# Layer 1's products later in a step, three PSUM slots and a split gather in the prologue

## The chip, the cores and the metric

One core of a Trainium2 chip. The metric is device time of the whole program in microseconds, from one launch; several runs are timed, and one execution is profiled.

## The reference

A DLRM tower: embeddings of 24 fields are looked up, a compressed interaction network (CIN) of three layers runs on them, and a small MLP follows. B = 1024 samples, F = 24 fields, D = 16, each layer 64 wide.

```python
e = jnp.stack([tbl_f[ids[:, f]] for f in range(24)], axis=1)       # (1024, 24, 16)
Xk = X0 = e
for W in (W0, W1, W2):                                             # (F * H_prev, 64) each
    Wr = W.reshape(F, Xk.shape[1], 64)
    Xk = jnp.einsum('bfd,bhd,fho->bod', X0, Xk, Wr)
    outs.append(Xk.sum(axis=2))
z = jnp.concatenate(outs, axis=1)                                  # (1024, 192)
h = jnp.concatenate([z, dense_ctx], axis=1)
h = relu(h @ W_top1 + b_top1); h = relu(h @ W_top2 + b_top2); y = h @ W_top3
```

All inputs and results are float32.

## The kernel before, in words

The samples are cut into 8 tiles of 128. For a tile, x0 is held as 2048 columns (16 depths of 128 samples) in two halves h of 1024.

**Getting x0.** POOL gathers a tile's 24 fields by 24 indirect DMAs (L367), a tile at a time; the gather of tile t waits until tile t-2 has been split, since it goes into the same buffer. DVE splits a tile into three bf16 parts (`split`, L291 to L297, four instructions). PE transposes them in two rounds, ("xt", 0) and ("xt", 1); ACT copies each to `x0parts`. From there PE "spreads" rows of x0 into PSUM with matmuls by a selector (`spread_x0`, L567). There are two PSUM slots for it, `spread0` and `spread1`, each as large as one half.

**Layer 1** of a tile is six products of 120 x 1024 on DVE (three chunks c in each half), in the code ("L1", c, 0, h). One factor is `common`, a spread that ACT copies to SBUF. The other is, in the prologue, a spread that is read from PSUM, and in the steps `turned[c]`: SP stores `common` to DRAM (L332) and loads it back rearranged (L344). PE contracts each product with the weights into x1 (L593). When the three chunks of a half are contracted, ACT copies x1's half (`take_x1`).

**Layer 2** is 24 products of 128 x 1024 (fields in three groups g, units in four groups j, two halves). One factor is a spread in PSUM, which serves the four products of a group; the other is `units`: SP stores x1's half to DRAM (L316) and loads it back four times 512 KB, broadcast (L325). PE contracts them into x2, in `acc2` (two PSUM banks).

**Layer 3** is done by PE in "side" rounds (x2t, gram, z3, x0t) through the PSUM bank `misc`, which ACT empties after each.

**Order.** A prologue does split, transposes and layer 1 for tile 0. Then 8 steps run: step i has the 24 layer-2 products of tile i and, but for the last, the six layer-1 products of tile i + 1, so 30 places. `Plan` says at which places the layer-1 products stand (first argument), after which places ACT copies the two halves of `common`, which PSUM slot each uses, at which place a side round stands, and at which DVE splits a later tile. FIRST is step 0, MIDDLE steps 1 to 5, BEFORE_LAST step 6, FINAL step 7. Every engine runs through the places in order. PE contracts a product three places (LAG) after its own; ACT takes x1's half three places after its last chunk. Six `pairs` buffers hold products between DVE and PE, so that a product waits for the contraction six before. x1's second half is summed over the depth at place 4 of the next step.

SP issues all transfers in one fixed order, and waits in it: for tile t the store and loads of `turned` for h = 0, then for h = 1 (each load waits until the product that last read `turned[c]` is done), then the store and loads of `units` for h = 0 and for h = 1.

After the steps the MLP runs from tile 7's last rounds on.

Of the kernel before, what the change touches and what calls it, by code (L numbers as in the profile page):

```python
# [32 lines left out]
ALU = mybir.AluOpType  # L33
# [3 lines left out]
P = 128  # L37
B, F, D = 1024, 24, 16
# [3 lines left out]
BLK = 512  # L42
# [66 lines left out]
SIDE_FIRST = {6: ("xt", 0), 8: ("xt", 1), 22: ("x0t", 0)}  # L109
SIDE_LAST = {n: s for n, s in SIDE.items() if s[0] != "xt"}  # L110
MIDDLE = Plan((12, 14, 16, 21, 23, 26), (4, 8), (0, 1), SIDE, {20: 2})
FIRST = Plan((17, 19, 21, 24, 25, 26), (10, 13), (1, 0), SIDE_FIRST, {4: 1, 24: 2})
BEFORE_LAST = Plan((12, 14, 16, 21, 23, 26), (4, 8), (0, 1), SIDE)
# [4 lines left out]
SUM_AT = 4  # L118

# [12 lines left out]
def build_tower(nc, ids, tables, w0a, w0b, w1, w2, wt1a, wt1b, bt1, wt2, bt2, wt3, dense_t, sel_in,  # L132
                mask_in, ident_in, out):
    with ExitStack() as ctx:  # L134
# [3 lines left out]
        def sem(name):  # L138
            return ctx.enter_context(nc.semaphore(name))
# [66 lines left out]
        gathered = [sem(f"gathered{s}") for s in range(2)]  # L206
        split_step = sem("split_step")
# [74 lines left out]

        def split(eng, t, par):

            src = emb[par][:, :].rearrange("p (f d) -> p d f", f=F)
            r = rest[:, :].rearrange("p (d f) -> p d f", f=F)

            eng.wait_ge(gathered[par], (t - par) * (8 * F) + 16 * F)

            after(eng, common_done, 2 * t)  # L290
            eng.tensor_copy(parts[:, :, 0:F], src).then_inc(split_step, 1)  # L291
            eng.wait_ge(split_step, 4 * t + 1)
            eng.tensor_tensor(r, src, parts[:, :, 0:F], ALU.subtract).then_inc(split_step, 1)
            eng.wait_ge(split_step, 4 * t + 2)
            eng.tensor_copy(parts[:, :, F:2 * F], r).then_inc(split_step, 1)  # L295
            eng.wait_ge(split_step, 4 * t + 3)
            eng.tensor_tensor(parts[:, :, 2 * F:3 * F], r, parts[:, :, F:2 * F], ALU.subtract)\  # L297
                .then_inc(split_step, 1)
# [59 lines left out]
        @block.gpsimd  # L358
        def _(pool):
            def gather(t):  # L360

                e3 = emb[t % 2][:, :].rearrange("p (f d) -> p f d", f=F)
                if t >= 2:

                    pool.wait_ge(split_step, 4 * (t - 1))
                for f in range(F):
                    pool.indirect_dma_start(  # L367
                        out=e3[:, f, :], out_offset=None, in_=tables[f],
                        in_offset=bass.IndirectOffsetOnAxis(ap=ids_sb[:, t, f:f + 1], axis=0),
                    ).then_inc(gathered[t % 2], 16)  # L370


            pool.wait_ge(ids_in, 16)
            for t in range(TILES):
                gather(t)

        @block.vector
        def _(dve):
# [25 lines left out]
            split(dve, 0, 0)  # L404

            for n, what in enumerate(L1_ITEMS):

                dve.wait_ge(common_done, what[3] + 1)
                if n == 5:

                    dve.wait_ge(x1_done, 1)

                dve.wait_ge(spread_ready, 2 + n + 1)
                product(n, what, spread[n % 2], 0, n % PAIR_BUFS)
                if n == 5:
                    sum_x1(0, 0)
# [36 lines left out]
        def _(act):  # L453
# [55 lines left out]
            for h in range(2):  # L509
                take_common(h, h, h)  # L510
# [52 lines left out]
        def _(pe):  # L563
            def spread_x0(first, rows, src, h, ring):

                for half in range(2):
                    last = pe.matmul(spread[ring][0:rows, half * BLK:(half + 1) * BLK], sel[:, first:first + rows],  # L567
                                     src[:, cols(h, half)], start=True, stop=True)
                last.then_inc(spread_ready, 1)

            def spread_item(what, x0_next, ring):

                _, c, _, h = what
                spread_x0(SEL_L1 + c * COMMON_ROWS, COMMON_ROWS, x0_next, h, ring)
# [60 lines left out]

            side_round(("xt", 0), 1, -1)
            side_round(("xt", 1), 1, -1)

            pe.wait_ge(misc_free, 2)
            for h in range(2):  # L640
                spread_x0(SEL_COMMON, COMMON_ROWS, x0parts[0], h, h)
            for n, what in enumerate(L1_ITEMS):

                if n < 2:
                    pe.wait_ge(common_done, n + 1)
                else:
                    pe.wait_ge(pairs_done, n - 1)
                spread_item(what, x0parts[0], n % 2)
                if n >= LAG:
                    contract(n - LAG, L1_ITEMS[n - LAG], 0, (n - LAG) % PAIR_BUFS)  # L650
            for n in range(PRO - LAG, PRO):
                contract(n, L1_ITEMS[n], 0, n % PAIR_BUFS)

            def body(i, slot):
# [4 lines left out]
                for n, what in enumerate(items):  # L659
# [9 lines left out]
                    for place, buf, use in uses:  # L669
# [10 lines left out]
                        if use[0] == "common":  # L680
                            if use[1] == 0:

                                pe.wait_ge(misc_free, rounds(i) + last_transpose(i) + 1)
                            spread_x0(SEL_COMMON, COMMON_ROWS, x0parts[1 - slot], use[1], buf)
                        else:
                            spread_x0(SEL_ROWS + use[1] % FIELD_GROUPS * P, P, x0parts[slot], use[1] // FIELD_GROUPS, buf)
# [127 lines left out]
```

## Time and profile before

| | us |
|---|---|
| median of 3 runs | 581.04 (577.13 to 581.82) |
| the profiled execution | 581.14 |
| its span, first to last instruction | 579.3 |
| PE busy | 390.9 (67%) |
| DVE busy | 305.4 (53%) |
| POOL busy | 188.6 (33%) |
| ACT busy | 128.0 (22%) |
| bytes moved by DMA | 64.78 MB, mean 112 GB/s |

Times in the rows are microseconds from the span's start. In a timeline a row is: start, time until the last of its instructions ends, engine, line, operation, written<-read, shape, how many are merged, and in brackets how long the engine was idle before and what ended that; "remote" and "issue" are releasers that the view has no instruction for. SPq is SP issuing a DMA, not the transfer. In the table by windows a row is: the window, its length, then busy us (and instructions) of PE, PE's weight loads, DVE, ACT and POOL, TensorE's granted clock as a share of full, the DMA engines' busy share, and GB/s.

### The profile page before, as it was taken

How to read it: one execution, taken by the hardware profiler on the slowest of the kernel's cores; microseconds unless marked ns; L12 is line 12 of the kernel's file. 1: busy time of each engine (PE TensorE's matmuls, PEld its weight loads, DVE VectorE, ACT ScalarE, POOL GpSimd, SP SyncE). 2: the span in 40 equal slices, each digit the busy share in tenths (PEclk: the TensorE clock that was granted, in tenths of full speed). 3: DMA queues.
4: the chain of work that ended last, by engine and by line, in shares of the span. 5: the costliest groups of instructions: out<-in, count | busy, mean ns of one | idle time of the engine just before them, and what ended most of it. 6: DMA issues, size and time to landing. Idle time of an engine off the chain costs nothing. (4 is left out here: it accounts for less than half of the span.)

```text
span 579.3 us, 6457 instructions
## 1 busy us (share of the span) xinstructions
PE 390.9 (67%) x2436; PEld 145.2 (25%) x2436; DVE 305.4 (53%) x305; ACT 128.0 (22%) x228; POOL 188.6 (33%) x196
## 2 busy tenths in 40 slices
PE   0010234574096459954997399739999899999998
PEld 0010000021021124211422142214234234234455
DVE  1010020383196347943795379536996995999000
ACT  1000100010132012311241224102332332313533
POOL 5777773037407700771077206720000000000000
PEclk9999999579589659986997699759999999999999
DMA  5000000584037743764376337743674784780000
GB/s 162 6 7 7 7 7 3 126 204 113 12 113 188 158 118 105 186 152 117 114 177 159 115 113 169 168 115 110 146 192 129 205 212 146 208 199 3 1 0 1
DMA packets 27204, 64.78 MB, mean 112 GB/s; under 512 B 7247, under 2 KB 10759, under 8 KB 27180
## 3 DMA queue, kind: packets, MB, share of 16 engines
q1 hardware_dynamic: 21036, 62.87, 41.1%
q0 software_dynamic: 6144, 1.59, 3.3%
q8 instruction: 15, 0.25, 0.2%
q14 instruction: 9, 0.07, 0.0%
HBM read 58.06 MB, written 6.38 MB: 111 GB/s over the span
## 5 line engine op out<-in xcount | busy, mean ns | idle before, releaser
L395 DVE TENSOR_TENSOR pairs<-spread,units 128x1024 f32<-128x1024 f32 x192 | 225.3, 1219 | 121.2 <-remote 61.7
L367 POOL DMA_INDIRECT emb<-in_tbl,ids_sb x192 | 188.4, 981 | 192.7 <-DVE parts L297 133.0
L593 PE MATMUL acc<-pairs,w_sb 128*64 128x512 f32 x768 | 210.6, 655 | 6.8 <-DVE pairs L395 5.7
L567 PE MATMUL spread<-x0parts,sel 72*128 72x512 bf16 (+1 forms) x140 | 51.8, 461 | 125.7 <-ACT x2t L455 42.8
L593 PEld LDWEIGHTS acc<-pairs,w_sb 128*64 128x64 f32 x768 | 48.0, 145 | 102.9 <-issue 62.3
L395 DVE TENSOR_TENSOR pairs<-turned,common 120x1024 f32<-120x1024 f32 x42 | 51.1, 1219 | 13.4 <-PE acc L593 7.8
L567 PEld LDWEIGHTS spread<-x0parts,sel 72*128 72x128 bf16 (+1 forms) x140 | 11.9, 125 | 174.7 <-issue 107.2
L593 PE MATMUL acc<-pairs,w 120*64 120x512 f32 x180 | 49.9, 637 | 3.5 <-DVE z L400 2.0
L455 ACT ACTIVATE x<-acc 128x512 f32<-128x512 f32 x31 | 18.6, 599 | 140.8 <-PE acc L593 77.8
L395 DVE TENSOR_TENSOR pairs<-spread,common 120x1024 f32<-120x1024 f32 x6 | 7.4, 1225 | 62.0 <-issue 40.9
L610 PE MATMUL misc<-ident_b,parts 128*72 128x128 bf16 x120 | 10.4, 235 | 40.6 <-DVE parts L295 37.3
L468 ACT ACTIVATE x0diag<-misc,mask 128x384 f32<-128x384 f32 x64 | 31.7, 612 | 17.7 <-PE misc L613 17.7
L455 ACT ACTIVATE common<-spread 120x1024 f32<-120x1024 f32 x16 | 16.4, 1023 | 71.8 <-remote 56.7
L628 PEld LDWEIGHTS misc<-x0diag,x2t 128*64 128x64 f32 x512 | 26.2, 138 | 20.0 <-issue 18.6
L628 PE MATMUL misc<-x0diag,x2t 128*64 128x104 f32 x512 | 28.5, 254 | 0.0
L455 ACT ACTIVATE x0parts<-misc 72x1024 bf16<-72x1024 bf16 x15 | 15.2, 1015 | 47.9 <-PE misc L610 47.9
L455 ACT ACTIVATE gram<-misc 128x416 f32<-128x416 f32 x32 | 16.6, 517 | 40.1 <-PE misc L628 39.3
L455 ACT ACTIVATE x2t<-misc 128x512 f32<-128x512 f32 x16 | 9.5, 596 | 61.6 <-PE misc L618 31.2
L610 PEld LDWEIGHTS misc<-ident_b,parts 128*72 128x72 bf16 x120 | 7.9, 121 | 52.4 <-issue 47.8
L593 PEld LDWEIGHTS acc<-pairs,w 120*64 120x64 f32 x180 | 10.4, 141 | 26.3 <-issue 13.5
L291 DVE CAST parts<-emb 128x384 bf16<-128x384 f32 x8 | 3.8, 475 | 24.7 <-DMA emb<-in_tbl,ids_sb 24.7
L727 PE MATMUL spread<-units,wt_sb 128*128 128x512 f32 (+2 forms) x48 | 14.4, 453 | 0.0
(38 smaller groups left out, 149.9 us busy)
## 6 DMA issues: line engine op xcount, KB each, us to landing
units<-x_dram SPq DMA_DIRECT2D x64, 512.0 KB
turned<-x_dram SPq DMA_DIRECT2D x42, 480.0 KB
x_dram<-x SPq DMA_DIRECT2D x32, 128.0 KB
emb<-in_tbl,ids_sb POOLq DMA_INDIRECT x192
x_dram<-common SPq DMA_DIRECT2D x14, 96.0 KB
x_dram<-common SPq DMA_DIRECT2D x14, 56.0 KB
w_sb<-in_w SPq DMA_DIRECT2D x2, 384.0 KB
wt_sb<-in_wt SPq DMA_DIRECT2D x1, 512.0 KB
```

The lines of the kernel that those rows point to most:

```text
L291: eng.tensor_copy(parts[:, :, 0:F], src).then_inc(split_step, 1)
L367: pool.indirect_dma_start(out=e3[:, f, :], out_offset=None, in_=tables[f], in_offset=bass.IndirectOffsetOnAxis(ap=ids_sb[:, t, f:f + 1], a ...
L395: dve.tensor_tensor(pairs[buf][0:rows, :], source[0:rows, :], other[0:rows, h * HALF:(h + 1) * HALF], ALU.mult).then_inc(pairs_done, 1)
L455: return act.activation(dst, src, ACT.Copy)
L468: last = act.activation(x0diag[:, :, :, b, 0:L2_CHUNKS], x0, ACT.Copy, scale=mask[:, b:b + 1])
L567: last = pe.matmul(spread[ring][0:rows, half * BLK:(half + 1) * BLK], sel[:, first:first + rows], src[:, cols(h, half)], start=True, stop= ...
L593: last = pe.matmul(acc[half * H:(half + 1) * H, :], w, pairs[buf][0:rows, half * BLK:(half + 1) * BLK], start=first, stop=final)
L610: last = pe.transpose(xt_bank(i + 1, r)[:, d * P:(d + 1) * P], parts[:, r * 8 + d, :], ident_b[:, :])
L628: last = pe.matmul(misc[e * H:(e + 1) * H, k * 8 * NC:(k + 1) * 8 * NC], x2t[:, r * GK + k, :], x0diag[:, r * GK + k, e, :, :], start=True ...
L727: last = pe.matmul(bank(o)[:, 0:n], wt2_sb[:, k, m * P:(m + 1) * P], h1(k)[:, at:at + n], start=(k == 0), stop=(k == N1 // P - 1))
```

## The change

The places of layer 1 go from 12, 14, 16, 21, 23, 26 to 17, 19, 21, 24, 26, 28 in steps 1 to 6. In step 0 they go from 17, 19, 21, 24, 25, 26 to 20, 21, 22, 24, 26, 28; there the copies of `common` move from 10 and 13 to 13 and 16 (and swap slots), the rounds of xt from 6 and 8 to 9 and 11, x0t from 22 to 23, the split of tile 1 from place 4 to 8 and that of tile 2 from 24 to 25.

In the prologue the split of tile 0 is done in two pieces: fields 0 to 17 when their gathers have landed (own semaphores), the other six when theirs have. PE starts the transposes when both are done. The spreads of the prologue use `spread0`, `spread1` and `acc2` in turn, and their order changes from common h0, common h1, items 0 to 5 to common h0, items 0, 1, 2, common h1, items 3, 4, 5. DVE's sixth product no longer waits for x1's first half. SP's order of transfers is not touched.

```diff
-SIDE_FIRST = {6: ("xt", 0), 8: ("xt", 1), 22: ("x0t", 0)}
+SIDE_FIRST = {9: ("xt", 0), 11: ("xt", 1), 23: ("x0t", 0)}
-MIDDLE = Plan((12, 14, 16, 21, 23, 26), (4, 8), (0, 1), SIDE, {20: 2})
-FIRST = Plan((17, 19, 21, 24, 25, 26), (10, 13), (1, 0), SIDE_FIRST, {4: 1, 24: 2})
-BEFORE_LAST = Plan((12, 14, 16, 21, 23, 26), (4, 8), (0, 1), SIDE)
+L1_AT = (17, 19, 21, 24, 26, 28)
+MIDDLE = Plan(L1_AT, (4, 8), (0, 1), SIDE, {20: 2})
+FIRST = Plan((20, 21, 22, 24, 26, 28), (13, 16), (0, 1), SIDE_FIRST, {8: 1, 25: 2})
+BEFORE_LAST = Plan(L1_AT, (4, 8), (0, 1), SIDE)
+EARLY = 18
+PRO_USES = [("common", 0), 0, 1, 2, ("common", 1), 3, 4, 5]
...
+        def pro_source(n):
+            return (spread[1], acc2.rearrange("p a c -> p (a c)"), spread[0], acc2.rearrange("p a c -> p (a c)"),
+                    spread[0], spread[1])[n]
...
-                    ).then_inc(gathered[t % 2], 16)
+                    ).then_inc(gathered[t % 2] if t else early_in if f < EARLY else late_in, 16)
...
-            split(dve, 0, 0)
+            dve.wait_ge(early_in, EARLY * 16)
+            split_fields(dve, 0, 0, EARLY, early_split, 0)
+            dve.wait_ge(late_in, (F - EARLY) * 16)
+            split_fields(dve, 0, EARLY, F, split_step, 0)
             for n, what in enumerate(L1_ITEMS):
                 dve.wait_ge(common_done, what[3] + 1)
-                if n == 5:
-                    dve.wait_ge(x1_done, 1)
-                dve.wait_ge(spread_ready, 2 + n + 1)
-                product(n, what, spread[n % 2], 0, n % PAIR_BUFS)
-                if n == 5:
-                    sum_x1(0, 0)
+                dve.wait_ge(spread_ready, PRO_USES.index(n) + 1)
+                product(n, what, pro_source(n), 0, n % PAIR_BUFS)
+            dve.wait_ge(x1_done, 1)
+            sum_x1(0, 0)
...
-            for h in range(2):
-                spread_x0(SEL_COMMON, COMMON_ROWS, x0parts[0], h, h)
-            for n, what in enumerate(L1_ITEMS):
-                if n < 2:
-                    pe.wait_ge(common_done, n + 1)
+            for use in PRO_USES:
+                if use == ("common", 0):
+                    spread_x0(SEL_COMMON, COMMON_ROWS, x0parts[0], 0, spread[0])
+                elif use == ("common", 1):
+                    pe.wait_ge(pairs_done, 1)
+                    spread_x0(SEL_COMMON, COMMON_ROWS, x0parts[0], 1, spread[1])
+                    contract(0, L1_ITEMS[0], 0, 0)
                 else:
-                    pe.wait_ge(pairs_done, n - 1)
-                spread_item(what, x0parts[0], n % 2)
-                if n >= LAG:
-                    contract(n - LAG, L1_ITEMS[n - LAG], 0, (n - LAG) % PAIR_BUFS)
-            for n in range(PRO - LAG, PRO):
-                contract(n, L1_ITEMS[n], 0, n % PAIR_BUFS)
+                    if use == 2:
+                        pe.wait_ge(common_done, 1)
+                    elif use in (3, 4):
+                        pe.wait_ge(pairs_done, use - 1)
+                    elif use == 5:
+                        pe.wait_ge(common_done, 2)
+                    spread_item(L1_ITEMS[use], x0parts[0], pro_source(use))
+                    if use in (3, 4):
+                        contract(use - 2, L1_ITEMS[use - 2], 0, use - 2)
+            for n in range(LAG, PRO):
+                contract(n, L1_ITEMS[n], 0, n)
```

## Rows read from the trace of the kernel before

**Rows 1.** Busy time by window: prologue, a gather step, a step without, last three.

```profile
39.00:104.00 65.00, 16.13 (x36) 4.04 (x36) 6.12 (x5) 3.45 (x4) 41.44 (x44) 0.96 0.08 6
303.00:362.00 59.00, 45.10 (x292) 16.03 (x290) 38.48 (x38) 14.18 (x25) 24.68 (x26) 0.86 0.56 141
464.00:506.00 42.00, 39.76 (x282) 14.55 (x284) 35.68 (x33) 13.21 (x24) 0.00 (x0) 1.00 0.69 186
421.00:536.00 115.00, 109.88 (x810) 41.61 (x812) 101.22 (x94) 34.76 (x65) 0.00 (x0) 1.00 0.62 161
```

**Rows 2.** Waits of the whole span: us in total, times, longest us.

```profile
DVE pairs L395 <- remote: 81.1, 14, 11.3
```

**Rows 3.** Timeline of the prologue, all engines.

```profile
34.84 0.48 DVE L291 CAST parts<-emb 128x384 bf16<-128x384 f32 x1 [24.74 <-DMA emb<-in_tbl,ids_sb]
...
37.29 1.04 PE L610 MATMUL misc<-ident_b,parts 128*72 128x128 bf16 x8 [37.29 <-DVE parts L295]
...
56.84 1.02 ACT L455 ACTIVATE x0parts<-acc 72x1024 bf16<-72x1024 bf16 x1 [17.46 <-remote]
...
57.91 1.96 PE L567 MATMUL spread<-x0parts,sel 72*120 72x512 bf16 x4 [18.74 <-ACT x0parts L455]
...
62.44 1.02 ACT L455 ACTIVATE common<-spread 120x1024 f32<-120x1024 f32 x1 [4.58 <-issue]
...
68.04 1.02 ACT L455 ACTIVATE common<-spread 120x1024 f32<-120x1024 f32 x1 [4.58 <-remote]
...
92.60 0.94 POOL L367 DMA_INDIRECT emb<-in_tbl,ids_sb  x1 [0.31 <-issue]
...
104.58 0.60 ACT L455 ACTIVATE x<-acc 128x512 f32<-128x512 f32 x1 [35.51 <-remote]
```

**Rows 4.** Timeline of step 0, POOL's next gather and DVE.

```profile
122.92 0.94 POOL L367 DMA_INDIRECT emb<-in_tbl,ids_sb  x1 [29.38 <-DVE parts L297]
...
123.17 9.14 DVE L395 TENSOR_TENSOR pairs<-spread,units 128x1024 f32<-128x1024 f32 x8
...
137.34 2.36 DVE L395 TENSOR_TENSOR pairs<-spread,units 128x1024 f32<-128x1024 f32 x2 [5.04 <-PE spread L567]
...
154.55 1.23 DVE L395 TENSOR_TENSOR pairs<-spread,units 128x1024 f32<-128x1024 f32 x1 [8.57 <-remote]
```

**Rows 5.** Timeline around the start of step 3, ACT, POOL and PE.

```profile
290.87 3.96 ACT L468 ACTIVATE x0diag<-misc,mask 128x384 f32<-128x384 f32 x8 [0.74 <-PE misc L613]
...
291.46 0.94 POOL L367 DMA_INDIRECT emb<-in_tbl,ids_sb  x1 [27.48 <-DVE parts L297]
...
301.46 1.02 ACT L455 ACTIVATE x0parts<-misc 72x1024 bf16<-72x1024 bf16 x1
...
319.37 1.02 ACT L455 ACTIVATE common<-spread 120x1024 f32<-120x1024 f32 x1 [8.37 <-issue]
...
327.03 0.60 ACT L455 ACTIVATE x2t<-misc 128x512 f32<-128x512 f32 x1 [6.64 <-remote]
...
327.76 1.03 PE L567 MATMUL spread<-x0parts,sel 72*128 72x512 bf16 x2 [9.58 <-ACT x2t L455]
```

**Rows 6.** SP's queue, from step 4's units on.

```profile
411.38 2.49 SPq L325 DMA_DIRECT2D units<-x_dram  x4
...
468.10 2.47 SPq L325 DMA_DIRECT2D units<-x_dram  x4
...
480.00 2.41 SPq L344 DMA_DIRECT2D turned<-x_dram  x3
...
489.48 2.40 SPq L344 DMA_DIRECT2D turned<-x_dram  x3
...
499.06 2.49 SPq L325 DMA_DIRECT2D units<-x_dram  x4
```

**Rows 7.** Timeline of step 5, DVE's first product of layer 1.

```profile
440.67 1.23 DVE L395 TENSOR_TENSOR pairs<-turned,common 120x1024 f32<-120x1024 f32 x1 [5.09 <-DMA turned<-x_dram]
```

More of the change, by code:

```diff
@@ L206, in build_tower @@
         gathered = [sem(f"gathered{s}") for s in range(2)]
+        early_in = sem("early_in")
+        late_in = sem("late_in")
+        early_split = sem("early_split")
         split_step = sem("split_step")
@@ L281, in steps, with split_fields @@
             body(TILES - 1, 1)
-        def split(eng, t, par):
[L285 to L298, printed above, removed]
+        def pro_source(n):
+            return (spread[1], acc2.rearrange("p a c -> p (a c)"), spread[0], acc2.rearrange("p a c -> p (a c)"),
+                    spread[0], spread[1])[n]
+        def split_fields(eng, par, lo, hi, done, base):
+            src = emb[par][:, :].rearrange("p (f d) -> p d f", f=F)[:, :, lo:hi]
+            r = rest[:, :].rearrange("p (d f) -> p d f", f=F)[:, :, lo:hi]
+            part = [parts[:, :, k * F + lo:k * F + hi] for k in range(PARTS)]
+            eng.tensor_copy(part[0], src).then_inc(done, 1)
+            eng.wait_ge(done, base + 1)
+            eng.tensor_tensor(r, src, part[0], ALU.subtract).then_inc(done, 1)
+            eng.wait_ge(done, base + 2)
+            eng.tensor_copy(part[1], r).then_inc(done, 1)
+            eng.wait_ge(done, base + 3)
+            eng.tensor_tensor(part[2], r, part[1], ALU.subtract).then_inc(done, 1)
+        def split(eng, t, par):
+            eng.wait_ge(gathered[par], (t - par) * (8 * F) + par * (16 * F))
+            eng.wait_ge(common_done, 2 * t)
+            split_fields(eng, par, 0, F, split_step, 4 * t)
         block = ctx.enter_context(nc.Block())
@@ L509, in _ @@
             for h in range(2):
-                take_common(h, h, h)
+                take_common(PRO_USES.index(("common", h)), h, h)
             for h in range(2):
@@ L563, in _, with spread_x0, spread_item @@
         def _(pe):
-            def spread_x0(first, rows, src, h, ring):
+            def spread_x0(first, rows, src, h, dst):
                 for half in range(2):
-                    last = pe.matmul(spread[ring][0:rows, half * BLK:(half + 1) * BLK], sel[:, first:first + rows],
+                    last = pe.matmul(dst[0:rows, half * BLK:(half + 1) * BLK], sel[:, first:first + rows],
                                      src[:, cols(h, half)], start=True, stop=True)
                 last.then_inc(spread_ready, 1)
-            def spread_item(what, x0_next, ring):
+            def spread_item(what, x0_next, dst):
                 _, c, _, h = what
-                spread_x0(SEL_L1 + c * COMMON_ROWS, COMMON_ROWS, x0_next, h, ring)
+                spread_x0(SEL_L1 + c * COMMON_ROWS, COMMON_ROWS, x0_next, h, dst)
             def contract(number, what, tile, buf):
@@ L683, in body @@
                                 pe.wait_ge(misc_free, rounds(i) + last_transpose(i) + 1)
-                            spread_x0(SEL_COMMON, COMMON_ROWS, x0parts[1 - slot], use[1], buf)
+                            spread_x0(SEL_COMMON, COMMON_ROWS, x0parts[1 - slot], use[1], spread[buf])
                         else:
-                            spread_x0(SEL_ROWS + use[1] % FIELD_GROUPS * P, P, x0parts[slot], use[1] // FIELD_GROUPS, buf)
+                            spread_x0(SEL_ROWS + use[1] % FIELD_GROUPS * P, P, x0parts[slot], use[1] // FIELD_GROUPS, spread[buf])
                     if n >= LAG:
```

1 line of the change is left out of this document (added).

## The prediction

> **What bounds the kernel now.** I read the busy time by stage first, then the waits, then the order of time in the prologue and in one step, then SP's queue. The stages differ [rows 1]. The prologue from 39 to 104 us is nearly empty: DVE is busy 6 us of 65 and DMA 8%, while POOL issues gathers for 41 us. A step that meets a gather, such as 303 to 362 us, takes 59 us and holds 38.5 us of DVE; one without, 464 to 506 us, takes 42 us with 35.7 us of DVE and a DMA share of 0.69. DVE loses 81 us in 14 waits for something that the view calls remote [rows 2].
>
> The prologue shows what that is [rows 3]. PE issues both common spreads in one burst that ends at 59.87 us (57.91 + 1.96), but ACT copies the first at 62.44 and the second only at 68.04. ACT was free from 63.46, so the second signal of a pair made in the same microsecond came 5.6 us after the first. Signals that leave PE arrive in order, 5.6 us apart, while POOL gathers. ACT's and DVE's signals are not slow: PE starts at 57.91, right after the ACT copy of 56.84 + 1.02. The last gather is issued at 92.60; the rest of the queue is through by 104.58, when ACT takes x1. So POOL's gathers, not the number of PSUM slots, set the end of the prologue.
>
> The same happens once in each of the next five windows. In the first step POOL starts at 122.92; DVE runs eight products in 9.14 us, a pitch of 1.13 us, then waits 5.04 and 8.57 us [rows 4]. In a middle step the gather starts at 291.46, ACT still copies x0parts on time at 301.46, takes common only at 319.37, and x2t at 327.03, upon which PE, idle for 9.58 us, goes on [rows 5]. I call this moment, 35 us after the gather's start, the release.
>
> In the last three steps there is no gather, and the transfers bind. From SP's units issue at 411.38 to that at 499.06 the next group is always issued when the one before has landed [rows 6]: 11.9 us from units (468.10) to turned (480.00), 9.5 to the second turned (489.48), 9.6 to units (499.06).
>
> **Prologue and early split.** The split of tile 0 starts at 34.84, when the last of 24 fields has landed, and PE at 37.29 [rows 3]. The late part covers a quarter of the columns, so xt starts earlier by between 0 (fixed cost only) and 2.45 us (all of it). It saves nothing behind it: the second xt signal already waits from 39 to 56.84. The new order puts eleven PE signals ahead of the one that frees x1's first half (two xt, two common, five items, two contractions) instead of twelve, but at the release all that is queued comes at once. I take -0.5 us. Bounds: one slot each way, -5.6 and +5.6. The third slot (acc2) costs no copy; its next user is the first layer-2 contraction, long after. DVE's sixth product no longer waits for x1, which hides under the same release.
>
> The page "TensorE: Matmul & The Clock Gate" of the Trainium skill, section "The cost: per-tile semaphore tail", has increments serialize at about 26 ns each. By that rule the 5.6 us would belong to hops and slots, and the time would be that of rival A below, about 566; the row of 68.04 speaks against it.
>
> **First step.** Gather 3 follows split 1, which moves from ahead of product 4 to ahead of product 8: four products, 4.5 us, later. So does its release (from about 158 to 162 us). In exchange DVE has four more products behind it then. Equal so far. What is left is that Layer 1 stands at 20 to 22, where DVE needs no new spread in the slow time, and that common h1, placed later, is again at risk of coming only at the release. Common is due earlier in the step relative to its readers, so I take -2 us; bounds -5 (both commons through before the signals slow, DVE two products further at the release) and +2 (common h1 only at the release, so that the product at 24 waits for its store and load).
>
> **Four middle windows.** x1's second half is now taken after product 28 instead of 26, two products (2.3 us) later, and its contraction lies past the step's end, in PE's second place of the next step. ACT waits for it ahead of the x0parts copy that it makes at 301.46 now [rows 5]. PE's next transposes, its contraction of product 29 and the next spreads queue behind that copy. PE still reaches the place where it stands until the release today, but common's first copy (319.37 now) moves to the release, 1.02 us ahead of the x2t copy that frees PE. Against that stands the spread of layer 2's fourth field group, one PE place earlier without Layer 1 ahead of it: about -0.6 us. One more product after the release, mostly covered by PE's backlog: +0.35. Together +0.75 us, four times: +3. Bounds: -0.6 each (-2.4), and +6 each (+24) if ACT's wait falls into the slow signals. Layer 1's turned fields can't be late: 17 is eleven products after the release. units come some 4 us later at products 1 to 3, which the wait before the release covers.
>
> **Last steps.** Here nothing covers it. x1's first half follows product 21 instead of 16: 5 x 1.13 = 5.7 us later; and ACT's eight mask copies, 3.96 us from 290.87 in the same place of a step [rows 5], now lie ahead of x1's copy instead of behind it: another 0.8 us where they end late. SP serves stores and loads in a fixed order, so units h0, x1 h1's store, units h1, both turned groups and the next units shift by the same 6.5 us from 411 us on; the order of transfers has no gap in which to catch up, since in each of the two steps it takes 42 to 43 us whatever DVE does. The 5.09 us that DVE waits at 440.67 for turned [rows 7] vanish, and as much appears at products 0 to 3, which wait for the four units one by one, up to 3 us apart (11.9 us for a group of four). The last step has no later place to win that back. I take +6.5 us; bounds 0 (all hidden) and +8.
>
> "DMA: Bandwidth & Descriptors" of the Trainium skill, section "Bandwidth", gives 341 GB/s for 1 MB. At that rate, an estimate, a group of units (2 MB) would take 6 us, the chain would have slack and rival C below would hold, about 581; here the stage moves 186 GB/s [rows 1].
>
> **Sum.** -0.5 - 2 + 3 + 6.5 = +7 us on the profiled execution's 581.14 us: 588. That execution lies at the median of the runs, 581.04 (577.13 to 581.82), so nothing is added.
>
> **Rivals.** (A) The slots were the limit: the 5.6 us are delay for each signal, not spacing. Then common, item 0 and item 1 leave together, and one spacing is saved at each of four places: x1 comes 4 x 5.6 = 22 us before 104.58, and 588 - 22 = 566, faster. For it: nearly every prologue instruction starts 5.6 us after the last. Against: 62.44 and 68.04. It decides if the copies of common and the first product no longer keep that spacing.
> (B) ACT's wait for x1 h1 is caught: the signal of product 28's contraction arrives after the signals have slowed, x0parts and PE's next places wait for it, and each window loses up to 6 us instead of 0.75. Two windows caught give 598, four 609. For it: the wait stands some 12 us after the gather's start, where the slow signals begin. Against: x0parts is taken on time at 301.46 today.
> (C) The other side by the transfers: the late units are absorbed, because DVE has some 6 us of slack per step (42 us with 35.7 busy) and the first step gains its -5. Then the last term is 0 to 3: 588 - 6.5 = 581, not slower. It decides if the wait of 5.09 us goes and none comes at products 0 to 3. Against: the unbroken chain of [rows 6].
> That the prologue part does nothing is in the forecast already.
>
> **Numbers.** Forecast 0.45 (own range 583 to 594), A 0.12, B 0.20, C 0.23. A measurement of this kernel tells about 1%, 5.8 us, from no change: 575.2 and 586.9 are the bounds. Faster: A 0.12, of C 0.05: 0.17. Same: of C 0.17, of the forecast 0.20: 0.37. Slower: of the forecast 0.25, B 0.20, of C 0.01: 0.46. The range 574 to 600 holds the forecast, nearly all of C and most of B, and leaves out A and B's upper end, some 0.2.
>
> **What would show it.** Prologue right: x1 is taken within 2 us of 104.58, and spacing of 5.6 us stays until POOL ends. First step right: gather 3 starts near 127.5 us and the step ends up to 5 us earlier. Windows: x0parts is copied after x1 h1, a few us later than the 10 us after the gather's start that it is today, and release to release stays within 1.5 us. Last steps: no wait at product 12, waits for units at products 0 to 3, units issued about 6 us later relative to their step, and a last step of 34 to 36 us instead of 30. I am wrong if x1 comes much before 100 us, if a window is over 3 us longer, or if the last three steps together take no longer than the 115 us from 421 to 536 [rows 1].

## The result, and the profile after

The changed kernel takes 596.49 us (median of 10 runs, 593.75 to 600.94), the kernel before 581.06 (10 runs, 577.13 to 581.82). The ratio is 1.028, with a 95% interval of 1.025 to 1.031: 15.4 us slower, where 7 were forecast. The profiled execution took 596.42 us, with a span of 594.5, so it lies at the median.

The first reading is the start of each step's first product, taken from DVE's timeline, and the difference of step lengths.

| | step 0 starts | lengths of steps 0 to 7, us | ends | last three steps |
|---|---|---|---|---|
| before | 112.8 | 67.9, 63.3, 59.0, 58.6, 59.7, 43.1, 41.7, 30.0 | 536.0 | 114.7 |
| after | 112.9 | 68.8, 62.9, 58.1, 60.5, 58.6, 49.1, 46.6, 33.7 | 551.2 | 129.4 |

Until step 5 starts the two kernels are 0.5 us apart (421.3 and 421.8). All the rest of the loss, 14.7 us, comes in the three steps without a gather: +6.0, +4.9 and +3.7. The tail behind them is the same (43.3 us in both).

The busy time by window of the kernel after, for the windows that answer to [rows 1]: prologue, a gather step, a step without, the last three (length; busy us of PE, weight loads, DVE, ACT, POOL; granted clock; DMA share; GB/s).

```profile
39.00:104.00 65.00, 16.05 (x32) 3.73 (x32) 4.90 (x4) 3.06 (x3) 41.52 (x44) 1.00 0.08 6
303.00:362.50 59.50, 43.56 (x288) 16.58 (x288) 37.82 (x36) 14.05 (x25) 25.07 (x24) 0.86 0.52 134
470.90:517.50 46.60, 41.47 (x285) 15.65 (x286) 35.92 (x32) 13.50 (x25) 0.00 (x0) 0.93 0.65 170
421.80:551.20 129.40, 113.86 (x806) 43.74 (x804) 102.17 (x93) 36.27 (x67) 0.00 (x0) 0.92 0.58 152
```

The prologue is as empty as it was, and the gather step as long. In the step without a gather DVE does the same 36 us of work in 46.6 us instead of 42, and the transfers move 170 GB/s instead of 186: DVE is not fuller and the DMA engines are not either, so something makes both wait. TensorE's granted clock over the last three steps is 0.92 where it was 1.00.

Of DVE's waits over the whole span, those for PE's spreads and for `units` grew most: they were 29.7 and 13.0 us in the kernel before. After (us in total, times, longest):

```profile
DVE pairs L412 <- PE spread L585: 54.2, 23, 6.8
DVE pairs L412 <- DMA units<-x_dram: 34.0, 26, 5.2
```

DVE's timeline of step 6 shows where they stand. Its products are merged into a row where nothing separates them.

```profile
470.88 1.23 DVE L412 TENSOR_TENSOR pairs<-spread,units 128x1024 f32<-128x1024 f32 x1 [2.69 <-DMA units<-x_dram]
473.08 1.23 DVE L412 TENSOR_TENSOR pairs<-spread,units 128x1024 f32<-128x1024 f32 x1 [0.97 <-DMA units<-x_dram]
475.28 1.23 DVE L412 TENSOR_TENSOR pairs<-spread,units 128x1024 f32<-128x1024 f32 x1 [0.97 <-DMA units<-x_dram]
477.36 1.22 DVE L412 TENSOR_TENSOR pairs<-spread,units 128x1024 f32<-128x1024 f32 x1 [0.86 <-DMA units<-x_dram]
...
485.53 4.62 DVE L412 TENSOR_TENSOR pairs<-spread,units 128x1024 f32<-128x1024 f32 x4 [1.82 <-PE spread L585]
492.31 4.62 DVE L412 TENSOR_TENSOR pairs<-spread,units 128x1024 f32<-128x1024 f32 x4 [2.16 <-PE spread L585]
497.80 1.23 DVE L412 TENSOR_TENSOR pairs<-spread,units 128x1024 f32<-128x1024 f32 x1 [0.87 <-PE spread L585]
...
503.48 1.22 DVE L412 TENSOR_TENSOR pairs<-turned,common 120x1024 f32<-120x1024 f32 x1
```

Four products wait for `units`, 2.69 + 0.97 + 0.97 + 0.86 = 5.5 us; three more, at places 8, 12 and 16, wait for a spread of PE, 1.82 + 2.16 + 0.87 = 4.9 us. Before, the first twelve products of this step ran without either, and the only large wait stood at place 12.

```profile
484.80 1.23 DVE L395 TENSOR_TENSOR pairs<-turned,common 120x1024 f32<-120x1024 f32 x1 [6.16 <-PE acc L593]
```

The row names PE, but the contraction that this product needs, that of product 6, had ended at 478.4. I take it as a wait for `turned`, as in step 5 (5.09 us, [rows 7]); in e3 below the same wait is put down to `turned`. One wait was exchanged for two.

SP's queue over the same stretch closes the picture (answers to [rows 6]).

```profile
417.02 2.49 SPq L342 DMA_DIRECT2D units<-x_dram  x4
...
451.84 7.46 SPq L361 DMA_DIRECT2D turned<-x_dram  x3
...
466.13 2.49 SPq L342 DMA_DIRECT2D units<-x_dram  x4
...
500.23 5.24 SPq L361 DMA_DIRECT2D turned<-x_dram  x3
509.97 1.16 SPq L333 DMA_DIRECT2D x_dram<-x  x2
512.89 2.49 SPq L342 DMA_DIRECT2D units<-x_dram  x4
```

ACT's timeline shows the copy that the store at 509.97 waits for, x1's first half.

```profile
505.00 3.96 ACT L486 ACTIVATE x0diag<-misc,mask 128x384 f32<-128x384 f32 x8 [3.16 <-PE misc L631]
509.35 0.60 ACT L473 ACTIVATE x<-acc 128x512 f32<-128x512 f32 x1 [0.38 <-PE acc L611]
```

From one `units` issue to the next it is 512.89 - 466.13 = 46.8 us, and the way goes round: issue to first product 4.75 (470.88), to the start of product 21, the last of x1's first half, 32.6 (503.48), through PE to ACT's copy 5.9 (509.35), store and next issue 3.5 (512.89). In the kernel before, too, the store is issued as soon as ACT's copy is done, but the units come later behind it.

```profile
449.03 0.60 ACT L455 ACTIVATE x<-acc 128x512 f32<-128x512 f32 x1 [2.57 <-PE acc L593]
449.66 1.16 SPq L316 DMA_DIRECT2D x_dram<-x  x2
...
456.49 2.91 SPq L325 DMA_DIRECT2D units<-x_dram  x4
```

From the store's issue to the units' it is 6.8 us here and 5.3 us in the next turn (493.78 to 499.06); after, it is 4.6 us in step 5 (461.58 to 466.13) and 2.9 in step 6. The traffic in that stretch tells why (columns of [rows 1]; first before, then after).

```profile
449.66:456.49 6.83, 5.04 (x36) 1.49 (x34) 6.73 (x10) 3.96 (x8) 0.00 (x0) 1.00 0.74 201
509.97:512.89 2.92, 2.92 (x16) 0.88 (x14) 2.92 (x5) 0.00 (x0) 0.00 (x0) 1.00 0.39 90
```

Before, the loads of `turned` that were issued just ahead of the store were still moving, 201 GB/s in all; after, they are through when x1 comes, and 90 GB/s move. So against those 2.9 us the store had 3.9 and 2.4 us of slack before. The queue no longer sets the pace; this round trip does.

### The profile page after: what moved, and what is told of

The parts are those of the page before. It is cut to its first block and busy times, and to the rows that moved or that the text cites. A ratio compares the mean times of both kernels' runs of the same rounds, so it can differ in the third digit from the quotient of the medians.

```text
span 594.5 us, 6461 instructions
## 1 busy us (share of the span) xinstructions
PE 396.1 (67%) x2436; PEld 149.9 (25%) x2436; DVE 307.3 (52%) x309; ACT 127.8 (21%) x228; POOL 191.5 (32%) x196
## 5 line engine op out<-in xcount | busy, mean ns | idle before, releaser
L412 DVE TENSOR_TENSOR pairs<-spread,units 128x1024 f32<-128x1024 f32 x192 | 227.6, 1219 | 146.4 <-PE spread L585 54.2
L384 POOL DMA_INDIRECT emb<-in_tbl,ids_sb x192 | 191.3, 997 | 190.8 <-DVE parts L308 130.9
L611 PE MATMUL acc<-pairs,w_sb 128*64 128x512 f32 x768 | 214.9, 671 | 20.4 <-issue 11.9
L585 PE MATMUL spread<-x0parts,sel 72*128 72x512 bf16 (+1 forms) x136 | 50.2, 460 | 93.0 <-ACT x2t L473 38.0
L611 PEld LDWEIGHTS acc<-pairs,w_sb 128*64 128x64 f32 x768 | 49.9, 148 | 116.7 <-issue 90.9
L611 PE MATMUL acc<-pairs,w 120*64 120x512 f32 x180 | 51.9, 661 | 11.1 <-DVE z L417 11.1
L628 PE MATMUL misc<-ident_b,parts 128*72 128x128 bf16 x120 | 10.1, 231 | 49.7 <-DVE parts L306 36.5
L412 DVE TENSOR_TENSOR pairs<-spread,common 120x1024 f32<-120x1024 f32 x4 | 4.8, 1223 | 38.6 <-remote 38.6
L628 PEld LDWEIGHTS misc<-ident_b,parts 128*72 128x72 bf16 x120 | 7.7, 118 | 62.0 <-issue 49.5
L611 PEld LDWEIGHTS acc<-pairs,w 120*64 120x64 f32 x180 | 12.3, 148 | 39.7 <-issue 19.6
L611 PE MATMUL misc<-pairs,w 120*64 120x512 f32 x12 | 5.7, 1079 | 18.2 <-DVE pairs L412 18.2
L302 DVE CAST parts<-emb 128x384 bf16<-128x384 f32 (+2 forms) x9 | 4.0, 444 | 23.2 <-DMA emb<-in_tbl,ids_sb 23.2
```

The costliest lines, as they stand in the source:

```text
L302: eng.tensor_copy(part[0], src).then_inc(done, 1)
L384: pool.indirect_dma_start(out=e3[:, f, :], out_offset=None, in_=tables[f], in_offset=bass.IndirectOffsetOnAxis(ap=ids_sb[:, t, f:f + 1], a ...
L412: dve.tensor_tensor(pairs[buf][0:rows, :], source[0:rows, :], other[0:rows, h * HALF:(h + 1) * HALF], ALU.mult).then_inc(pairs_done, 1)
L585: last = pe.matmul(dst[0:rows, half * BLK:(half + 1) * BLK], sel[:, first:first + rows], src[:, cols(h, half)], start=True, stop=True)
L611: last = pe.matmul(acc[half * H:(half + 1) * H, :], w, pairs[buf][0:rows, half * BLK:(half + 1) * BLK], start=first, stop=final)
L628: last = pe.transpose(xt_bank(i + 1, r)[:, d * P:(d + 1) * P], parts[:, r * 8 + d, :], ident_b[:, :])
```

## The experiments

My theory after the result: x1's first half, contracted five products later, closes a loop units, products 0 to 21, x1, store, units, that is longer than the order of transfers it replaces, and so costs something every step. Rivals: the new prologue or first step; x1's second half; and PE's spreads by themselves, as the side rounds stand where layer 2 now runs 17 products in a row.

**e1, the new prologue with the old places** (edit of the kernel after).

```diff
-L1_AT = (17, 19, 21, 24, 26, 28)
+L1_AT = (12, 14, 16, 21, 23, 26)
...
-FIRST = Plan((20, 21, 22, 24, 26, 28), (13, 16), (0, 1), SIDE_FIRST, {8: 1, 25: 2})
+FIRST = Plan((20, 21, 22, 24, 25, 26), (13, 16), (0, 1), SIDE_FIRST, {8: 1, 25: 2})
```

> Layer 1 back at 12, 14, 16, 21, 23, 26 in steps 1 to 6 (25, 26 in step 0), with the new prologue, split and step 0. Theory (the loss sits in the last three steps and comes from layer 1's places): 578 to 584 us, the last three steps 114 to 117 us as in the kernel before, step 1 starting at 180 to 183 us. Rival (the new prologue or step 0 costs something later): 588 us or more.

Measured: 586.6 us, ratio 1.0095 (1.006 to 1.013), between the two ranges expected. The last three steps take 116.0 us, as expected and 1.3 more than before, so the large loss is not there. Step 0 takes 73.1 us (67.9 before), and step 1 starts at 186.0, later than expected. The prologue itself starts step 0 at the same 112.9.

**e2, the new places with the old prologue** (edit of the kernel before).

```diff
-MIDDLE = Plan((12, 14, 16, 21, 23, 26), (4, 8), (0, 1), SIDE, {20: 2})
-FIRST = Plan((17, 19, 21, 24, 25, 26), (10, 13), (1, 0), SIDE_FIRST, {4: 1, 24: 2})
-BEFORE_LAST = Plan((12, 14, 16, 21, 23, 26), (4, 8), (0, 1), SIDE)
+MIDDLE = Plan((17, 19, 21, 24, 26, 28), (4, 8), (0, 1), SIDE, {20: 2})
+FIRST = Plan((17, 19, 21, 24, 26, 28), (10, 13), (1, 0), SIDE_FIRST, {4: 1, 24: 2})
+BEFORE_LAST = Plan((17, 19, 21, 24, 26, 28), (4, 8), (0, 1), SIDE)
```

> The kernel before with only the places of layer 1 moved (step 0: 17, 19, 21, 24, 26, 28). Theory (the places alone are the loss): 592 to 599 us, the last three steps 126 to 131 us. Rival (places and prologue act together): 585 us or less.

Measured: 596.72 us, ratio 1.027 (1.023 to 1.030), last three steps 129.5. The places alone make the whole loss; step 0 is 66.8 here. So the first rival falls as an explanation of the 15 us, though the new first step is no gain either. (The losses of e1 and e2, 5.6 and 15.6 us, do not add up to the 15.4 of both: in the kernel after, step 0 costs only 0.9.)

**e3, only x1's first half back at 12, 14, 16**, and **e4, only the second half back inside the step** (edits of the kernel after).

```diff
-L1_AT = (17, 19, 21, 24, 26, 28)
+L1_AT = (12, 14, 16, 24, 26, 28)
```

> The changed kernel with the first half of layer 1 back at 12, 14, 16 and the second half left at 24, 26, 28. Theory (what costs is that x1's first half, and with it the units of the next step, follows place 21 instead of 16): 579 to 585 us, last three steps 114 to 119 us, DVE waits some 5 us at place 12 again and no more than 1 us for each unit at places 0 to 3. Rival (what costs is x1's second half past the end of the step, which holds ACT and PE): 590 us or more, last three steps over 124 us.

```diff
-L1_AT = (17, 19, 21, 24, 26, 28)
+L1_AT = (17, 19, 21, 24, 25, 26)
...
-FIRST = Plan((20, 21, 22, 24, 26, 28), (13, 16), (0, 1), SIDE_FIRST, {8: 1, 25: 2})
+FIRST = Plan((20, 21, 22, 24, 25, 26), (13, 16), (0, 1), SIDE_FIRST, {8: 1, 25: 2})
```

> The changed kernel with the first half left at 17, 19, 21 and the second half at 24, 25, 26, so that its contraction stays inside the step. Theory (x1's first half): 593 to 599 us, last three steps 126 to 132 us. Rival (x1's second half): 581 to 587 us, last three steps under 120 us.

e3: 588.33 us, ratio 1.012 (1.007 to 1.018), above the 579 to 585 expected; last three steps 117.6, as expected; the waits at place 12 are back (5.1 and 6.2 us, for `turned`) and the `units` waits at places 0 to 3 of steps 5 and 6 are gone. Most of the rest that it loses lies in step 0, 71.1. e4: 600.21 us, ratio 1.030 (1.027 to 1.034), a little over the 593 to 599 expected; last three steps 126.1, step 0 74.2. The loss hangs on the first half; the second is not its cause.

**e7, the first half at 15, 17, 19** (one run).

```diff
-L1_AT = (17, 19, 21, 24, 26, 28)
+L1_AT = (15, 17, 19, 24, 26, 28)
```

> The changed kernel with the first half of layer 1 at 15, 17, 19, two places earlier. Theory (each step's round trip from the last product of the first half to the next step's units sets the last three steps): between 117.6 us (last product at 16) and 129.4 us (at 21), 122 to 126 us. Rival (a fixed loss once x1 is late at all): 128 us or more.

589.9 us, last three steps 120.7, a little under the 122 to 126 expected. Between e3's 117.6 and the 129.4 of the kernel after, so the cost is graded by the place, but not in equal parts: 3.1 us for the three places from 16 to 19, 8.7 for the two from 19 to 21. The 8.7 us are not the place's alone: the granted clock over the last three steps is 1.00 in e3 and e7 and 0.92 in the kernel after.

**e6, units that wait for nothing** (edit of the kernel after; one run). `load_units` issues the four loads; `free` is a weight tensor, so steps 5 to 7 compute with other numbers. The loads of both halves then also stand ahead of x1's stores in SP's order.

```diff
             def spread_units(t, slot, h):
+                if t >= 5 and h == 0:
+                    load_units(t, slot, 0, free)
+                    load_units(t, slot, 1, free)
                 sp.wait_ge(x1_done, 2 * t + h + 1)
...
+                if t < 5:
+                    load_units(t, slot, h, x1_dram[h])
```

> The changed kernel in which the units of tiles 5 to 7 are loaded from a constant of the same size, ahead of x1 and without waiting for it, so that steps 5 to 7 compute something else; stores and bytes are the same. Theory (the loss is the round trip from place 21 over x1, its store and the units load to place 0, and PE's late spreads follow from it): last three steps 112 to 119 us, no waits for units at places 0 to 3, waits for spreads at 8, 12 and 16 under 2 us a step. Rival (PE is the bound in these steps by its own work): waits for spreads stay at 4 us a step or more, last three steps 121 to 127 us. Second rival (the transfers' rate): 127 us or more.

583.22 us; the last three steps take 115.0, as before the change (44.2, 41.0, 29.8). With the loop opened at the store, the loss is gone. DVE's timeline of its step 6 shows what is left.

```profile
467.18 4.62 DVE L422 TENSOR_TENSOR pairs<-spread,units 128x1024 f32<-128x1024 f32 x4 [1.11 <-issue]
...
478.61 4.62 DVE L422 TENSOR_TENSOR pairs<-spread,units 128x1024 f32<-128x1024 f32 x4 [1.15 <-PE spread L595]
485.39 4.62 DVE L422 TENSOR_TENSOR pairs<-spread,units 128x1024 f32<-128x1024 f32 x4 [2.16 <-PE spread L595]
490.88 1.22 DVE L422 TENSOR_TENSOR pairs<-spread,units 128x1024 f32<-128x1024 f32 x1 [0.87 <-PE spread L595]
```

The first four products run together, but places 8, 12 and 16 still wait for PE, 4.2 us, where I had expected under 2. So PE's waits are not made by the late units. Without the loop they only take the place of the wait for `turned`, at no cost.

**e5, the side rounds "gram" and z3 a place later** (edit of the kernel after), to see if PE's waits matter with the loop closed.

```diff
-SIDE = {0: ("xt", 0), 2: ("xt", 1), 5: ("x2t", 0), 7: ("x2t", 1), 9: ("gram", 0), 11: ("gram", 1),
-        13: ("gram", 2), 15: ("gram", 3), 17: ("z3", 0), 21: ("x0t", 0)}
+SIDE = {0: ("xt", 0), 2: ("xt", 1), 5: ("x2t", 0), 7: ("x2t", 1), 10: ("gram", 0), 12: ("gram", 1),
+        14: ("gram", 2), 16: ("gram", 3), 18: ("z3", 0), 21: ("x0t", 0)}
```

> The changed kernel with the gram rounds at 10, 12, 14, 16 instead of 9, 11, 13, 15 and z3 at 18, so that the spreads of the fourth and fifth field group stand ahead of a gram round on PE and not behind it. Theory (DVE's waits for spreads at places 8, 12 and 16, some 5 us a step, which the prediction did not have, lengthen the way from the first units to place 21 and so to the next units): the waits at 12 and 16 fall by 1 to 2 us a step together, the last three steps from 129.4 to 124 to 128 us, total 588 to 595 us. Rival (transfers bind, and what DVE saves it waits for units): the waits move to places 0 to 3, last three steps 129 to 130 us, total 594 to 598 us.

594.41 us, ratio 1.022 (1.015 to 1.028), last three steps 129.6. The wait at 12 fell from 2.2 to 1.4 us, the one at 16 stayed, and the waits for `units` grew, from 4.0 and 5.5 us in steps 5 and 6 to 4.8 and 5.7, as the rival has it. Alone this would say that only the transfers count. But it is a weak test: it moves PE's work by one place and leaves its amount between the units and product 21 as it was.

**e8, less work on PE** (edit of the kernel after; one run): three quarters of each "gram" round in the steps are left out.

```diff
                 else:
-                    for k in range(GK):
+                    for k in range(0 if isinstance(i, int) and i == TILES else GK - 1, GK):
                         for e in range(2):
```

> Leaves out three quarters of layer 3's gram products in the steps (the changed kernel otherwise; so layer 3's result is not the reference's): four of 16 matmuls in each of the four rounds at places 9 to 15, 4 x 0.66 = 2.6 us less of TensorE between places 8 and 16, where the changed kernel's DVE waits 2.16 us (place 12) and 0.87 us (place 16) for spreads. Theory: TensorE's lateness lies inside the round trip units - products - x1 - units, so what it loses the trip loses as well: the waits at 12 and 16 go to under 1 us together, steps 5 and 6 become 46 to 47.5 and 43.5 to 45 us (49.1 and 46.6 now) and the last three steps take 122 to 126 (129.4). Rival: the transfers alone hold the pace, and what DVE no longer waits at 12 and 16 it waits for units at 0 to 3: the last three steps stay at 128.5 to 130.

581.77 us; the last three steps take 120.3 (45.2, 44.2, 30.9), 9.1 less and somewhat under the 122 to 126 expected. DVE's timeline of step 6:

```profile
463.10 1.22 DVE L412 TENSOR_TENSOR pairs<-spread,units 128x1024 f32<-128x1024 f32 x1 [0.68 <-DMA units<-x_dram]
466.83 1.23 DVE L412 TENSOR_TENSOR pairs<-spread,units 128x1024 f32<-128x1024 f32 x1 [2.50 <-DMA units<-x_dram]
468.99 2.41 DVE L412 TENSOR_TENSOR pairs<-spread,units 128x1024 f32<-128x1024 f32 x2 [0.94 <-DMA units<-x_dram]
...
477.73 4.62 DVE L412 TENSOR_TENSOR pairs<-spread,units 128x1024 f32<-128x1024 f32 x4 [1.21 <-PE spread L585]
483.43 5.75 DVE L412 TENSOR_TENSOR pairs<-spread,units 128x1024 f32<-128x1024 f32 x5 [1.09 <-PE spread L585]
```

The wait at 16 is gone and the ones at 8 and 12 are down to 1.2 and 1.1 us, and what DVE saves there does not come back at the units (4.1 us here, 5.5 after). e6 and e8 together give the cause: the round trip is the bound, and PE's lateness at places 8, 12 and 16 is a part of it. Either edit gives most of the loss of the last three steps back, 14.4 and 9.1 of 14.7 us.

**g1, the prologue with the next gather held back** (edit of the kernel before), to test what holds the prologue, and with it rival A of the prediction.

```diff
+                if t == 1:
+                    pool.wait_ge(x1_done, 2)
```

> The kernel before, with the gather of tile 1 and all later ones held back until both halves of tile 0's x1 are taken. Theory (signals of PE arrive late because POOL gathers): no spacing of 5.6 us in the prologue, x1's first half taken at 46 to 60 us instead of 104.6, step 0 starts at 54 to 68 us and then waits at place 4 for tile 1's gather; total 555 to 578 us. Rival (the two PSUM slots or the hops themselves are slow): x1's first half still at 95 us or later, total 600 us or more.

591.7 us, ratio 1.020 (1.014 to 1.027). The total is no gain, as step 0 now meets two gathers back to back and lasts 122.5 us. But the timeline of the prologue, to be set against [rows 3], is clear.

```profile
41.54 1.94 ACT L457 ACTIVATE common<-spread 120x1024 f32<-120x1024 f32 x2 [1.20 <-PE spread L569]
...
43.84 4.85 DVE L397 TENSOR_TENSOR pairs<-spread,common 120x1024 f32<-120x1024 f32 x4 [6.64 <-PE spread L569]
...
55.20 0.60 ACT L457 ACTIVATE x<-acc 128x512 f32<-128x512 f32 x1 [11.72 <-PE acc L595]
```

With POOL idle, and two PSUM slots as before, both copies of `common` run back to back and x1 is taken at 55.20 us instead of 104.58. I had expected the total at 555 to 578; the mechanism showed, the total did not.

**g2, the gathers of tiles 3 to 7 spread over a step** (edit of the kernel before): each of the 24 indirect DMAs waits for a product of its own instead of running on.

```diff
+                    if t >= 3:
+                        pool.wait_ge(pairs_done, item(0, 5 + PER_STEP * (t - 3) + f * 29 // F) + 1)
```

> The kernel before, with the 24 gathers of each tile from 3 on issued one by one behind products, 24 in 30 places, instead of in one run. Theory (an unbroken run of gathers is what holds PE's signals back): steps 1 to 4 take 43 to 49 us instead of 59 to 63, total 510 to 545 us. Rival (each gather holds signals back, whatever its neighbours do): steps 1 to 4 stay at 55 us or more, total 575 us or more.

518.19 us, ratio 0.893 (0.888 to 0.899). Steps 0 to 4 take 48.6, 46.5, 49.5, 49.7 and 48.7 us. One of them, by the columns of [rows 1], holds the work of the gather step there in 49.5 us instead of 59:

```profile
208.00:257.50 49.50, 43.12 (x292) 15.27 (x290) 38.03 (x37) 14.19 (x25) 25.68 (x25) 0.93 0.71 177
```

**h2, the same pacing on the kernel after**, and **h1, pacing from tile 1 on** (edit of the kernel before).

```diff
+                    if t >= 3:
+                        pool.wait_ge(pairs_done, item(0, 9 + PER_STEP * (t - 3) + f * 29 // F) + 1)
```

> The changed kernel with the gathers from tile 3 on paced, 24 in 30 places, as in g2_paced. Theory (in a gather step the wait for the release covered layer 1's late places; without that wait each step pays the round trip): steps 1 to 4 take 49 to 54 us instead of 46.5 to 49.7 in g2_paced, total 535 to 555 us. Rival (only the last three steps pay): total 528 to 533 us.

```diff
-SIDE_FIRST = {6: ("xt", 0), 8: ("xt", 1), 22: ("x0t", 0)}
+SIDE_FIRST = {13: ("xt", 0), 15: ("xt", 1), 22: ("x0t", 0)}
...
-FIRST = Plan((17, 19, 21, 24, 25, 26), (10, 13), (1, 0), SIDE_FIRST, {4: 1, 24: 2})
+FIRST = Plan((21, 22, 23, 24, 25, 26), (17, 20), (1, 0), SIDE_FIRST, {12: 1, 29: 2})
...
+            def due(t, f):
+                if t == 1:
+                    return f + 1 if f < PRO else item(0, (f - PRO) * 11 // 18) + 1
+                if t == 2:
+                    return item(0, 11 + f * 17 // F) + 1
+                if t == 3:
+                    return item(0, 29 + f * 20 // F) + 1
+                return item(0, 49 + PER_STEP * (t - 4) + f * 29 // F) + 1
...
+                    if t:
+                        pool.wait_ge(pairs_done, due(t, f))
```

> The kernel before with every gather after tile 0's paced by products: tile 1's first six behind the products of the prologue, the others through step 0 up to place 10, tile 2's through the rest of step 0, tile 3's to place 18 of step 1, then 24 in 30 places; in step 0 the splits stand at 12 and 29, xt at 13 and 15, common at 17 and 20, layer 1 at 21 to 26. Theory (PE's signals are prompt where POOL is not in an unbroken run): x1's first half taken at 50 to 62 us, step 0 starts at 58 to 70 us and ends by 135 us, total 478 to 505 us. Rival (tile 1's and 2's gathers are too dense and hold step 0 as in g1): step 0 ends at 150 us or later, total 510 us or more.

h2: 527.44 us, ratio 0.917 (0.906 to 0.928), under both ranges. Its steps 1 to 4 did not become longer, as I had expected, but are a little shorter than g2's (45.5, 48.9, 48.3, 47.8), as the rival has it: about as long as the round trip of 46.8 us in any case. It loses 5.3 us in step 0 and 11 in the last three steps (127.2; g2 116.0). The waits of its whole span, in which DVE's largest is now the transfer of the round trip:

```profile
DVE pairs L414 <- DMA units<-x_dram: 40.9, 30, 5.9
```

h1: 508.77 us, ratio 0.887 (0.876 to 0.898), the shortest of all, but over the 478 to 505 expected. x1's first half is taken at 54.96 and step 0 starts at 63.2, but ends at 143.9, later than the 135 expected: DVE waits 8.0 and 7.5 us for gathers ahead of the splits at 12 and 29, 6.2 us at place 16 for "remote", and 5.8 and 4.4 us at 21 and 24 for `turned`.

## Why the prediction was right and wrong

**Prologue (-0.5): right.** x1 is taken at 104.67 us, 0.1 from where it was, with the spacing of 5.6 us kept. The kernel after, PE behind the split and ACT's copies (answers to [rows 3]):

```profile
36.47 1.04 PE L628 MATMUL misc<-ident_b,parts 128*72 128x128 bf16 x8 [36.47 <-DVE parts L306]
...
55.57 1.02 ACT L473 ACTIVATE x0parts<-acc 72x1024 bf16<-72x1024 bf16 x1 [17.00 <-remote]
61.18 1.02 ACT L473 ACTIVATE common<-spread 120x1024 f32<-120x1024 f32 x1 [4.59 <-issue]
83.57 1.02 ACT L473 ACTIVATE common<-spread 120x1024 f32<-120x1024 f32 x1 [21.37 <-remote]
104.67 0.60 ACT L473 ACTIVATE x<-acc 128x512 f32<-128x512 f32 x1 [20.08 <-remote]
```

The split in two pieces starts PE 0.8 us earlier (36.47 for 37.29), and nothing of it reaches the end. `common` h1, four signals later in the new order, is copied four times 5.6 us after h0: the signals stand in a line. g1 shows the line gone when POOL is idle, with two slots. Rival A is dead. The rule of the Trainium skill, "TensorE: Matmul & The Clock Gate", section "The cost: per-tile semaphore tail", that increments serialize at about 26 ns each, does not describe these 5.6 us.

**First step (-2): the gain did not come.** Gather 3 starts at 128.14, 0.6 us from the 127.5 that I gave, and the step is 0.9 us longer, inside the bounds of -5 and +2. In the timeline of DVE (answers to [rows 4]) the waits only moved:

```profile
149.15 2.36 DVE L412 TENSOR_TENSOR pairs<-spread,units 128x1024 f32<-128x1024 f32 x2 [10.75 <-remote]
158.25 1.23 DVE L412 TENSOR_TENSOR pairs<-spread,units 128x1024 f32<-128x1024 f32 x1 [6.74 <-remote]
```

The same new step takes 68.8 to 72.0 us in the profiles of the kernel after, e3, e5, e6, e7 and e8, and 73.1 and 74.2 in e1 and e4, which end it at 25, 26; the old one took 67.9 and, in e2, 66.8. So it costs something, about 1 to 5 us, where I forecast a gain: its two largest waits are for "remote", by my reading the slow signals of PE, and their number is what I did not count. That the 0.9 us lie inside the bounds does not make the reason right.

**Four middle windows (+3): no loss.** They differ by -0.4, -0.9, +1.9 and -1.1 us, together -0.5, inside the bounds of -2.4 and +24. x0parts is copied behind x1's second half, 13.6 us after the gather's start (10.0 before), and nothing is lost by it, as predicted. That `common`'s first copy would move to the release was wrong: it comes at 312.38, straight behind PE's spread, and the release at 326.45 stands 36.7 us after the gather's start (ACT's timeline of step 3, answers to [rows 5]).

```profile
302.84 0.60 ACT L473 ACTIVATE x<-acc 128x512 f32<-128x512 f32 x1 [8.22 <-PE acc L611]
303.33 1.01 ACT L473 ACTIVATE x0parts<-misc 72x1024 bf16<-72x1024 bf16 x1
...
312.38 1.02 ACT L473 ACTIVATE common<-spread 120x1024 f32<-120x1024 f32 x1 [4.44 <-PE spread L585]
326.45 0.60 ACT L473 ACTIVATE x2t<-misc 128x512 f32<-128x512 f32 x1 [13.04 <-remote]
```

No window lost up to 6 us, so rival B is out, by its own sign.

**Last steps (+6.5): the step that failed, by size; 14.7 were measured.** Its signs came as stated: no wait for `turned` at product 12, waits for units at products 0 to 3, a last step near 34 us. The shift itself came too: the units of tile 5 are issued at 417.02 instead of 411.38, 5.6 us later. The sentence that failed is "the order of transfers has no gap in which to catch up, since in each of the two steps it takes 42 to 43 us whatever DVE does". From it I let one shift of 6.5 us run through to the end, once. I had misread the two turns before (45.1 us from 411.38 to 456.49, 42.6 to 499.06), and "whatever DVE does" held only while x1's store had slack behind the loads of `turned`, 3.9 and 2.4 us. The later x1 used that up: from the issue of the second `turned` to that of the units it is 14.3 us (451.84 to 466.13) and 12.7 (500.23 to 512.89), where it was 10.3 and 9.6. From then on the queue waits for x1, x1 for product 21, and the products for the queue. A loop has no single shift; it has a period, 49.1 and 46.8 us in place of 45.1 and 42.6. So the units of tiles 5, 6 and 7 come 5.6, 9.6 and 13.8 us later than before, and the steps pay in turn: +6.0, +4.9, +3.7.

I had also left PE out of that sum. Its waits of 4.9 us at places 8, 12 and 16 were covered before by the wait for `turned`; with the first seventeen products in a row all on spreads they lie open, inside the loop. Without them the round trip would be 46.8 - 4.9 = 41.9 us, an estimate from those rows, no longer than the period before; e8, which takes 2.6 us of them away, measures 44.3 (458.63 to 502.95). The eight mask copies on ACT, which I priced at 0.8 us, cost nothing there: x1's copy waits 0.38 us for PE after them.

Rival C, the late units absorbed, is out: 5.5 us of waiting stands at products 0 to 3 of step 6.

The measured 596.49 us lie inside the stated range of 574 to 600, but by luck: that range reached so far for rival B, which did not happen, while the last term was bounded at +8.

What stays open in part is the half clock. In the last three steps the granted clock is 0.92, and PE's rows behind the wait for the fourth unit show it (step 5, first before, then after; from 429 to 435 us after, the granted clock is 0.50):

```profile
426.63 1.94 PE L593 MATMUL acc<-pairs,w_sb 128*64 128x512 f32 x8
...
429.79 1.11 PE L585 MATMUL spread<-x0parts,sel 72*120 72x512 bf16 x2 [2.75 <-DVE pairs L412]
430.82 3.68 PE L611 MATMUL acc<-pairs,w_sb 128*64 128x512 f32 x8
```

Eight matmuls that took 1.94 us before take 3.68, the lower of the two clock levels (1.2 for 2.4 GHz), after PE had been idle for 2.75 us. e6 keeps the waits at 12 (2.16) and 16 (0.87) at nearly full clock, so those are not the clock's. The wait at place 8 goes with it: from product 0 to product 8 of steps 5 and 6 the granted clock is 0.78 and 0.77 in the kernel after, with waits of 2.29 and 1.82 us; 0.79 and 0.88 in e2, with 1.83 and 1.26; 1.00 in e6, with 0.82 and 1.15. By these rows I estimate the clock's share at 0.7 to 1.5 us a step; no run changes the clock alone.

## What to carry to other kernels

Before a transfer is called the bound because its queue shows no gap, measure from the issue of a store to the issue of the load behind it, and compare with what a store takes with nothing ahead of it (here 6.8 and 5.3 us against 2.9). The difference is the slack of whoever feeds the store. A later producer costs little until that slack is gone, and then adds to every turn (here about 4 us). When a wait is removed, add up what it covered on the other engines, here 4.9 us of PE, and ask whether that now lies inside a loop from step to step. A shift is paid once; a longer period is paid in each step.

## What the runs showed of the hardware that was not expected

A dense run of indirect DMAs on POOL goes with late signals from PE, and it is how they are spread that matters, not the amount of gathering. The same 24 gathers per tile, with their waits spread over the products, take 63 us from the kernel before (581.21 to 518.19 in g2); with the prologue included the kernel takes 508.77 (h1). DVE's waits for "remote" from the end of the prologue to step 5 fall from 61.7 us before to 4.8 in g2. In g2 most of PE's signals to ACT are prompt inside a gather (its ACT timeline, step 2, where two other copies still end waits of 7.8 and 6.2 us for "remote"):

```profile
217.82 1.02 ACT L457 ACTIVATE common<-spread 120x1024 f32<-120x1024 f32 x1 [1.20 <-PE spread L569]
221.93 0.60 ACT L457 ACTIVATE x2t<-misc 128x512 f32<-128x512 f32 x1 [3.09 <-PE misc L620]
```

Whether it is the breaks or the lower rate that helps, and why PE's signals are caught and those of ACT and DVE are not, no run here tells. Pacing the gathers is worth four times what the change costs, and it would have been the edit to make: the 81 us of waits in [rows 2] were DVE's largest in the profile before.
